# A top-p graph layer in fp32: the second step's candidates in 13 segments of 256 columns instead of 16 of 208

## The chip, the cores and the metric

The kernel runs on one core of one Trainium2 chip. The metric is the device time of one execution in microseconds (us). "TensorE" does the matrix products (PE in the rows, PEld for its weight loads), "VectorE" is DVE, "ScalarE" is ACT, "GpSimd" is POOL, "SyncE" is SP.

## The reference

The input is x (3327 rows of 256 features) and a sparse weight matrix adj (3327 x 3327). Two graph layers follow, each with a layer norm and ReLU before it and x added after it. Only the first matters here. It runs two steps over all rows:

```python
def _adj_from_feats(Xa, W1, W2, W3):
    Q = Xa @ W1
    K = Xa @ W3
    logits = Q @ W2 @ K.T / TAU
    idx = jnp.argsort(-logits, axis=1)
    vals = jnp.take_along_axis(logits, idx, axis=1)
    csum = jnp.cumsum(jax.nn.softmax(vals, axis=1), axis=1)
    k_i = jnp.sum(csum < P_NUC, axis=1) + 1
...
    masked = jnp.where(keep, logits, -jnp.inf)
    return jax.nn.softmax(masked, axis=1)
...
for s in range(2):
    A = _adj_from_feats(Xa, W1, W2, W3)
    Xf, Xb, Xa = Rf @ Xf, Rb @ Xb, A @ Xa
    Z = Z + (Xf @ U1[s] + Xb @ U2[s] + Xa @ U3[s])
```

P_NUC is 0.9 and TAU is 1. Each row of 3327 logits keeps its k_i largest, that is its largest entries up to 0.9 of the softmax mass. Where several entries equal the smallest kept value, only the first of them by column are kept. The second layer is a masked attention and a graph convolution over the same adj.

## The kernel before

Rows go in 26 tiles of 128 (the last has 127 real rows); a row is padded to 3328 columns. The kernel has four stages: projections and setup (to about 80 us), step 0 of the first layer (to about 890 us), step 1 (to about 2180 us) and the second layer (to the end). Only step 1 has segments that the change touches.

Inside a step the four engines run as a pipeline over tiles, each with its own program. Iteration k of the pipeline handles tile k on VectorE, tile k+1's softmax guess on ScalarE and tile k-1's products on TensorE. Each engine's program is `tiles(eng, iteration)` (L285): three iterations written out, then a loop `Fori(1, PAIRS - 2)` with two iterations in its body (tiles 3 to 22), then five written out.

- **TensorE** (L599 to L619): the second half of the logits of tile k+1 (`logits`, L511, matmul L518, 8 chunks of up to 512 columns); transposes of the kept weights `a_buf` of tile k-1 (L473); then in alternation the product of those weights with the features (`a_product`, L540, matmul L484) and the product with adj for tile k (`s_product`, L521, matmul L530, 52 instructions of 512 columns' width in step 1); the products with U (`z_product`, L593); and the first half of the logits of tile k+2. Chunk 4 of the logits waits for `l_copied`, that is until ScalarE has copied chunks 0 to 3 out of the same PSUM banks.
- **ScalarE** (L855 to L878): copies logits chunks out of PSUM (`copy_logits`, L716, all copies are at L677). Its first chunk waits for `a_ready` of the tile that last used the buffer, which VectorE gives at the end of a tile. Then it copies transposed chunks for TensorE and computes the exponentials, the softmax sum and a guess of the cut value in between (L726 to L789). The guess of a tile ends at L787 (`guess_ready`).
- **VectorE** (L1308 to L1329): for tile k it waits for the guess (L1310), makes `targets` (L984 to L990) and a first finer guess (`mass_above`, L977), takes the row maximum of tile k+1 (`row_max`, L1263: L1265, L1267, after a wait for the copied logits), adds two pieces for the tiles before (L1280 to L1305), makes a second finer guess (L977 again), and then
  - `below_guess` (L1023): writes the entries below the guess `hi` into `a_buf`, zeros elsewhere, and sums them;
  - `rank_candidates(step)` (L1027): splits the row into `SEGMENTS[step]` segments, takes the 8 largest entries of each (L1032) into `cand`, keeps in `limit` the largest of the eighth values (L1034), and sorts the candidates eight at a time by MAX8 (L1039) and MATCH_REPLACE8 (L1042), 24 deep in step 0, 48 deep in step 1;
  - `cut_value` (L1045): finds the cut value `tau` by a running sum, counts how many entries equal to it are kept, and raises a flag for a row where `tau` is not above `limit` (L1068), for then a segment may have had more candidates than the eight taken;
  - in step 1 `mark_ties` (L1084): four operations over the candidates (L1088, L1089, L1091, L1094) choose which tied ones stay, and per segment one MATCH_REPLACE8, with the MATCH_VALUE_LOAD that belongs to it, writes a mark of 4.0 into the row at the tied ones that stay (L1099);
  - `keep` (L1103): one pass writes the kept weights to `a_buf` and their sum (L1108 in step 1, L1111 in step 0);
  - `finish` (L1224): if any row of the tile is flagged, `search_exactly` (L1154) runs: 42 halvings, each a full pass at L977 and five short operations, and five times `threshold` (L1114), with three full passes each. At the end L1235 writes 1/kept and gives `a_ready`.
- **SyncE** loads q, adj (832 KB a piece), and rows of x; **GpSimd** copies rows for the U products and applies gamma and beta. Neither has an instruction that depends on the number of segments.

The number of segments is set at one place, and two functions derive their sizes from it:

```python
SEGMENTS = (8, 16)
width, n_cand = NP // segments, 8 * segments
for s in range(segments):
    V.max(cand[:, 8 * s:8 * s + 8], a_buf[:, s * width:(s + 1) * width])
```

`cand` and `cand_left` also serve the second layer: `w_left = (cand_left, cand_tie)` (L148) is written and read at the full 128 columns (L648, L1348), and `hb` (L169) is the first 78 columns of `cand`.

Of the kernel before, what the change touches and what calls it, by code (L numbers as in the profile page):

```python
# [16 lines left out]
P = 128  # L17
# [34 lines left out]
FINE_REACH = (9.1, 21.2)  # L52
LOW = 0.01
DEPTH = (24, 48)
SEGMENTS = (8, 16)


def guess_scales(step):
# [14 lines left out]
def build(nc, x, adj_t, w1t, w2, w3, u_all, wh, wg, rows, gate_bias, out):  # L73
    V = nc.vector
    with ExitStack() as ctx:
        def sb(name, shape, dt=F32):
            return ctx.enter_context(nc.sbuf_tensor(name, shape, dt))
# [63 lines left out]
        f_den = sb("f_den", [P, 1])  # L141
        f_solved = sb("f_solved", [P, 1])
        f_cap = sb("f_cap", [P, 1])
        cand = sb("cand", [P, 8 * SEGMENTS[1]])
        cand_left = sb("cand_left", [P, 8 * SEGMENTS[1]])
        cand_tie = sb("cand_tie", [P, 8 * SEGMENTS[1]])
        cand_rank, cand_val = cand_left, cand
        w_left = (cand_left, cand_tie)  # L148
        ranked = sb("ranked", [P, DEPTH[1]])
# [780 lines left out]
        def _(dve):  # L930
# [96 lines left out]
            def rank_candidates(step):  # L1027

                segments, rounds = SEGMENTS[step], DEPTH[step] // 8
                width, n_cand = NP // segments, 8 * segments  # L1030
# [53 lines left out]
            def mark_ties(par):  # L1084

                segments = SEGMENTS[1]
                width, n_cand = NP // segments, 8 * segments
# [381 lines left out]
```

How the kernel before makes its waits and increments, by code:

```python
        @block.sync  # L306
# [22 lines left out]
            def load_adj(step, k):  # L329
                for half in range(2):
                    piece = 2 * (step * NT + k) + half
                    sp.wait_ge(adj_used, piece + 1)
                    if step == 0:
                        sp.wait_ge(adj_added, piece + 1)
                    sp.dma_start(ring[:, half, :], adj_t[bass.ds(2 * k + half, 1), :, :].rearrange(
                        "a p n -> (a p) n")).then_inc(adj_in[half], 16)
            def load_x_row(t):
                sp.wait_ge(x1_ready, 1 + t)
                sp.dma_start(x_st, x[:, bass.ds(t * D, D)]).then_inc(x_row_in, 16)
            for step in range(2):
                sp.wait_ge(kq_ready, 1 + (step + 1) * NT)
                load_q(step, 0, 0)
                load_q(step, 1, 1)
                if step == 1:
                    sp.wait_ge(adj_added, 2 * NT + 2)
                    sp.wait_ge(l_done, NL * NT)
                    sp.dma_start(u_sb, u_all).then_inc(u_in, 16)
                    sp.dma_start(gamma, rows[:, 0:D]).then_inc(ln_in, 16)
# [2 lines left out]
                def loads(k, par):  # L354
                    if real(k + 2):
                        sp.wait_ge(l_done, NL * (step * NT + k + 1))
                        load_q(step, k + 2, par)
                    if real(k):
                        load_adj(step, k)
                    if step == 1 and real(k - 3):
                        load_x_row(k - 3)
# [567 lines left out]
        @block.vector  # L929
# [406 lines left out]
            dve.wait_ge(late_in, 64)
```

## Time and profile before

| | |
|---|---|
| Median of 3 runs | 2860.47 us (2858.45 to 2863.25) |
| Profiled execution | 2860.14 us, span 2858.2 us |
| TensorE busy | 2701.9 us, 95% |
| VectorE busy | 2185.6 us, 76% |
| ScalarE busy | 1735.7 us, 61% |
| GpSimd busy | 116.6 us, 4% |
| Mean granted clock of TensorE | 0.978 of full speed |

The span is the time from the first to the last instruction of the profiled execution; its own device time is 1.9 us longer. Busy shares are averages over four stages that have different limits, so they are read by stretch. "The chain that ended last" is followed back from the last instruction, at each step to what released it or to the instruction before it on its engine; "DVEq" in it is VectorE's queue, in which an instruction waits behind an earlier one. "Issue" is time for which the trace shows no releaser. The granted clock of TensorE is 2.4 GHz at full speed and 1.2 GHz at the lower of its two levels.

### The profile page before, as it was taken

Reading aid. Unit: us, or ns where it says so; the run is one execution under the profiler, and the core shown is the slowest. Engines: PE = TensorE matmul, PEld = TensorE weight load, DVE = VectorE, ACT = ScalarE, POOL = GpSimd, SP = SyncE. Lnnn points to the kernel's source line nnn. Section 1 sums busy time; section 2 is a strip of 40 time slices with the busy share of each in tenths; the row PEclk is TensorE's granted clock in tenths of the full one; section 3 lists DMA queues with packets and bytes.
Section 4 is the critical chain, followed back from the end, with each engine's and each line's share of the span. In section 5 each row is a group of like instructions: output and inputs, shape, how many; then the busy total and the mean of one; then the engine's idle time right before and its main releaser. Section 6 shows DMA issues by size and latency. Waiting matters only on the chain.

```text
span 2858.2 us, 41212 instructions
## 1 busy us (share of the span) xinstructions
PE 2701.9 (95%) x11968; PEld 1997.0 (70%) x11968; DVE 2185.6 (76%) x5101; ACT 1735.7 (61%) x3180; POOL 116.6 (4%) x170
## 2 busy tenths in 40 slices
PE   6699999999998499999999999999998999999997
PEld 4477777777785266666666666666666888888886
DVE  4678778778775888888988898889982477666773
ACT  4878878888874777777777777778743311111110
POOL 0000000000000001010011101010101000000000
PEclk9899999999998799999999999999999999999999
DMA  1121111111111011111011111111101022222220
GB/s 66 41 74 51 62 64 50 62 63 50 62 61 64 14 38 42 47 34 53 28 54 32 49 32 49 39 42 39 40 28 65 24 79 91 87 77 77 77 79 29
DMA packets 40599, 151.10 MB, mean 53 GB/s; under 512 B 5937, under 2 KB 19696, under 8 KB 40048
## 3 DMA queue, kind: packets, MB, share of 16 engines
q1 hardware_dynamic: 40432, 149.53, 15.2%
q14 instruction: 143, 1.17, 0.1%
q8 instruction: 24, 0.39, 0.1%
HBM read 142.70 MB, written 3.41 MB: 51 GB/s over the span
## 4 chain that ended last, share of the span: by engine, by line
PE 35%; DVE 35%; DVEq 15%; issue 10%; ACT 3%; DMA 1%; ACTq 1%; SPq 0%; POOL 0%; POOLq 0%
PE bank_l L664 10%; PE bank_t L659 10%; DVE cand L1032 6%; DVE a_buf L1023 6%; DVE tops L1267 5%; DVEq L979 5%; PE bank_s L530 5%; DVE a_buf L1099 4%; PE bank_xa L484 4%; DVEq L1234 2%; DVEq L1221 2%; DVE col_part L1242 1%; DVE ranked L1039 1%; DVEq L1244 1%; DVEq L1043 1%
## 5 line engine op out<-in xcount | busy, mean ns | idle before, releaser
L530 PE MATMUL bank_s<-fb,ring 128*128 128x512 f32 x1352 | 619.6, 594 | 0.0
L530 PEld LDWEIGHTS bank_s<-fb,ring 128*128 128x128 f32 x1352 | 252.4, 190 | 244.2 <-issue 234.7
L484 PE MATMUL bank_xa<-xs,tr 128*128 128x256 f32 x1352 | 325.6, 382 | 10.1 <-ACT tr L677 10.1
L530 PE MATMUL bank_s<-xs,ring 128*128 128x257 f32 x1352 | 330.0, 379 | 0.8 <-DMA ring<-in_adj_t 0.8
L484 PE MATMUL bank_xa<-xa,tr 128*128 128x256 f32 x1352 | 321.0, 379 | 0.0
L484 PEld LDWEIGHTS bank_xa<-xa,tr 128*128 128x128 f32 x1352 | 251.9, 189 | 86.3 <-issue 59.8
L659 PE MATMUL bank_t<-fb,e 128*128 128x258 f32 x1352 | 299.0, 380 | 1.3 <-ACT fb L677 1.3
L664 PE MATMUL bank_l<-xa,kq 128*128 128x257 f32 x1352 | 297.9, 379 | 2.1 <-DVE kq L1371 2.1
L914 ACT ACTIVATE a_buf<-a_buf 128x3328 f32<-128x3328 f32 x26 | 77.4, 2977 | 356.0 <-DVE a_buf L1364 356.0
L484 PEld LDWEIGHTS bank_xa<-xs,tr 128*128 128x128 f32 x1352 | 248.1, 189 | 59.4 <-ACT tr L677 28.5
L659 PEld LDWEIGHTS bank_t<-fb,e 128*128 128x128 f32 x1352 | 255.8, 189 | 40.2 <-issue 1.5
L664 PEld LDWEIGHTS bank_l<-xa,kq 128*128 128x128 f32 x1352 | 255.9, 189 | 40.1 <-DVE kq L1371 2.5
L530 PEld LDWEIGHTS bank_s<-xs,ring 128*128 128x128 f32 x1352 | 251.8, 189 | 36.6 <-issue 2.2
L518 PE MATMUL bank_l<-kq,q_st 64*128 64x512 f32 (+1 forms) x624 | 188.3, 614 | 88.8 <-ACT e L677 82.5
L726 ACT ACTIVATE junk_act<-e,shifts 128x3327 int8<-128x3327 f32 x52 | 159.7, 3072 | 139.4 <-DVE shifts L1269 139.4
L768 ACT ACTIVATE junk_act<-e,g_point 128x3327 int8<-128x3327 f32 x78 | 239.5, 3071 | 6.6 <-issue 0.4
L762 ACT ACTIVATE junk_act<-e,g_point 128x3327 int8<-128x3327 f32 x78 | 238.5, 3058 | 0.0
L1032 DVE MAX8 cand<-a_buf 128x8 f32<-128x208 f32 (+1 forms) x624 | 222.7, 433 | 3.8
L677 ACT ACTIVATE e<-bank_l 128x512 f32<-128x512 f32 (+1 forms) x312 | 147.7, 547 | 114.2 <-DVE inv_kept L1235 64.3
L518 PEld LDWEIGHTS bank_l<-kq,q_st 64*128 64x128 f32 x624 | 75.6, 198 | 193.1 <-issue 150.3
L1023 DVE SCALAR_TENSOR_TENSOR a_buf<-e,hi 128x3328 f32<-128x3328 f32 x52 | 191.6, 3684 | 15.1 <-PE bank_l L473 9.6
L977 DVE SCALAR_TENSOR_TENSOR junk<-e,guess 128x3327 uint8<-128x3327 f32 x52 | 191.2, 3678 | 0.4 <-issue 0.4
(217 smaller groups left out, 3910.4 us busy)
## 6 DMA issues: line engine op xcount, KB each, us to landing
ring<-in_adj_t SPq DMA_DIRECT2D x104, 832.0 KB, 4.6
e<-in_adj_t SPq DMA_DIRECT2D x52, 832.0 KB, 5.8
fb<-in_x SPq DMA_DIRECT2D x2, 1664.0 KB, 8.4
q_st<-kq SPq DMA_DIRECT2D x104, 32.0 KB, 3.1
kq<-in_x SPq DMA_DIRECT2D x26, 128.0 KB, 4.3
out<-stage SPq DMA_DIRECT2D x25, 128.0 KB, 1.7
kq<-in_u_all SPq DMA_DIRECT2D x1, 1536.0 KB, 6.6
ring<-in_rows SPq DMA_DIRECT2D x1, 384.0 KB, 3.6
```

What stands on the lines that cost most here:

```text
L484: last = mm(o, t[:, b * P:(b + 1) * P], other, start=start, stop=stop)
L518: mm(tiles_of(l_banks[c % 4], c), q_st[par][part, :], half_tiles(kq[step], c)[part], start=True, stop=True).then_inc(l_done, 1)
L530: last = mm(bank_s[:, 0:width], ring[:, half, b * P:(b + 1) * P], src[:, j * row:j * row + width], start=(j == 0), stop=(j == NT - 1))
L659: last = mm(bank_t[par][:, 0:W], e_buf[par][:, j * P:(j + 1) * P], g_rows[:, j * W:(j + 1) * W], start=(j == 0), stop=(j == NT - 1))
L664: last = mm(bank_l[par][:, 0:D + 1], kq[par][:, j * P:(j + 1) * P], hh[:, j * W:j * W + D + 1], start=(j == 0), stop=(j == NT - 1))
L677: return nc.scalar.activation(dst, src, ACT.Copy, scale=scale)
L726: nc.scalar.activation(junk_act[:, 0:N], e_buf[par][:, 0:N], ACT.Exp, scale=0.5, bias=shifts[par][:, 1:2], accum_out=z_half[:, :])
L762: nc.scalar.activation(junk_act[:, 0:N], e_buf[par][:, 0:N], ACT.Sign, scale=-1.0, bias=g_point[:, :], accum_out=g_sign[:, :])
L768: nc.scalar.activation(junk_act[:, 0:N], e_buf[par][:, 0:N], ACT.Relu, scale=-1.0, bias=g_point[:, :], accum_out=g_relu[:, :])
L977: V.scalar_tensor_tensor(out=junk[:, 0:N], in0=e[:, 0:N], scalar=bound, in1=e[:, 0:N], op0=ALU.is_ge, op1=ALU.mult, accum_out=mass[:, :])
L1023: V.scalar_tensor_tensor(out=a_buf[:, :], in0=e[:, :], scalar=hi[:, :], in1=e[:, :], op0=ALU.is_lt, op1=ALU.mult, accum_out=mass[:, :])
L1032: V.max(cand[:, 8 * s:8 * s + 8], a_buf[:, s * width:(s + 1) * width])
```

## The change

The second entry of `SEGMENTS` becomes 13. In step 1 a segment is then 3328 / 13 = 256 columns wide in place of 208, and there are 104 candidates in place of 128. Step 0 keeps its 8 segments of 416. The three candidate buffers are written as 128 columns outright, the width they had before, since the second layer uses all of it.

```diff
-SEGMENTS = (8, 16)
+SEGMENTS = (8, 13)
...
-        cand = sb("cand", [P, 8 * SEGMENTS[1]])
-        cand_left = sb("cand_left", [P, 8 * SEGMENTS[1]])
-        cand_tie = sb("cand_tie", [P, 8 * SEGMENTS[1]])
+        cand = sb("cand", [P, P])
+        cand_left = sb("cand_left", [P, P])
+        cand_tie = sb("cand_tie", [P, P])
```

## Rows read from the trace of the kernel before

**Rows 1.** The page's chain that ended last, shares of the span by engine.
```profile
PE 35%; DVE 35%; DVEq 15%; issue 10%; ACT 3%; DMA 1%; ACTq 1%; SPq 0%; POOL 0%; POOLq 0%
```
**Rows 2.** Stretches of the span: length, busy us of PE, PEld, DVE, ACT, POOL, clock, DMA.
```profile
1540.00:1840.00 300.00, 295.39 (x1167) 187.35 (x1166) 263.05 (x774) 223.29 (x402) 28.76 (x40) 1.00 0.13 42
```
**Rows 3.** The chain in order of time: start us, us, what; three tiles of the second step.
```profile
1512.09 3.69 DVE a_buf L1023
...
1560.76 3.68 DVE a_buf L1023
...
1606.58 3.68 DVE a_buf L1023
```
**Rows 4.** Timeline of VectorE (last row: ScalarE): start us, us, engine line op.
```profile
97.08 4.04 DVE L1032 MAX8 cand<-a_buf 128x8 f32<-128x416 f32 x8
...
1515.86 4.52 DVE L1032 MAX8 cand<-a_buf 128x8 f32<-128x208 f32 x16
...
1529.58 0.36 DVE L1099 MATCH_REPLACE8 a_buf<-cand,e 128x208 f32<-128x208 f32 x1
...
1534.74 0.36 DVE L1099 MATCH_REPLACE8 a_buf<-cand,e 128x208 f32<-128x208 f32 x1
...
1541.98 0.15 DVE L984 TENSOR_SCALAR tgt<-z 128x1 f32<-128x1 f32 x1 [2.88 <-issue]
...
1547.75 0.07 DVE L1265 MEMSET tops<- 128x8 f32 x1 [0.20 <-issue]
...
1587.98 0.16 DVE L1235 RECIPROCAL inv_kept<-kept 128x1 f32<-128x1 f32 x1
...
1592.65 0.30 ACT L677 ACTIVATE e<-bank_t 128x127 f32<-128x127 f32 x1
```
**Rows 5.** Timeline of TensorE in the second step.
```profile
976.95 2.26 PE L518 MATMUL bank_l<-kq,q_st 64*128 64x512 f32 x5 [40.34 <-ACT e L677]
...
980.51 2.56 PE L473 MATMUL bank_l<-ident,a_buf 128*128 128x128 f32 x12
...
1028.27 1.47 PE L473 MATMUL bank_l<-ident,a_buf 128*128 128x128 f32 x12
...
1075.05 1.47 PE L473 MATMUL bank_l<-ident,a_buf 128*128 128x128 f32 x12
...
1590.36 1.23 PE L518 MATMUL bank_l<-kq,q_st 64*128 64x512 f32 x5 [1.17 <-ACT e L677]
...
1972.02 1.47 PE L473 MATMUL bank_l<-ident,a_buf 128*128 128x128 f32 x12
...
2018.69 1.47 PE L473 MATMUL bank_l<-ident,a_buf 128*128 128x128 f32 x12
```
**Rows 6.** Waits from 940 to 2140 us: total us, times, longest.
```profile
ACT e L677 <- DVE inv_kept L1235: 63.6, 22, 12.5
...
PE bank_l L518 <- ACT e L677: 50.6, 10, 40.3
```
**Rows 7.** VectorE's groups by form over the span: count, busy us, mean ns.
```profile
L977 DVE SCALAR_TENSOR_TENSOR junk<-e,guess 128x3327 uint8<-128x3327 f32 x52 | 191.2, 3678 | 0.4 <-issue 0.4
L1267 DVE MAX8 tops<-e 128x8 f32<-128x3327 f32 x52 | 188.6, 3627 | 3.8
...
L1032 DVE MAX8 cand<-a_buf 128x8 f32<-128x208 f32 x416 | 117.5, 360 | 1.9
L1032 DVE MAX8 cand<-a_buf 128x8 f32<-128x416 f32 x208 | 105.2, 578 | 1.9
...
L1039 DVE MAX8 ranked<-cand_left 128x8 f32<-128x128 f32 x130 | 38.3, 294 | 9.5
...
L1042 DVE MATCH_REPLACE8 cand_left<-ranked,cand_left 128x128 f32<-128x128 f32 x104 | 28.7, 276 | 0.0
...
L1039 DVE MAX8 ranked<-cand_left 128x8 f32<-128x64 f32 x52 | 11.8, 228 | 3.8
...
L1042 DVE MATCH_REPLACE8 cand_left<-ranked,cand_left 128x64 f32<-128x64 f32 x26 | 5.4, 209 | 0.0
```

## The prediction

> **What bounds the kernel now.** The chain that ended last, read first, splits evenly: 35% TensorE, 35% VectorE, 15% VectorE's queue [rows 1]. An average over stages cannot say which engine decides in the second step, the only stage that the change touches. So I read the stretches next. In 300 us from the middle of the second step TensorE is busy 295.4 us and VectorE 263.1 us [rows 2]. TensorE looks full, yet the chain there runs through VectorE: it visits L1023 of each tile, 48.67 and then 45.82 us apart, 94.49 us for two tiles [rows 3]. The long gap holds a pause of 2.88 us at a turn of the loop, between L1235 and L984 [rows 4].
>
> TensorE's own pace shows where nothing holds it: its twelve transposes of a tile (L473) start at 1972.02 and again at 2018.69, 46.67 us apart, and at 1028.27 and 1075.05, 46.78 us [rows 5]. Two tiles cost it 93.3 to 93.6 us, so it is 0.9 to 1.2 us per pair faster than VectorE. The difference appears as one wait per pair, 1.17 us before L518 at 1590.36 [rows 5]. In the whole step there are 10 such waits with 50.6 us, the longest 40.3 us [rows 6]. That one is the filling at the start, when TensorE has no first tile; the other 9 add up to 10.3 us. The path is: VectorE ends a tile (L1235), ScalarE copies the next logits out of PSUM (its wait for L1235 is 63.6 us over 22 times [rows 6]), and only then are the banks free for L518. **So VectorE's end of a tile sets the pace, with TensorE only 1% behind it.**
>
> **What the change removes, part by part.** Per tile of the second step, and VectorE only; no DMA, wait, or order of steps changes, and nothing is moved past SP's or POOL's queues. The three candidate buffers keep their 128 columns, so addresses stay too.
>
> Segment maxima (L1032): 16 instructions of 208 columns take 4.52 us; start to start that is (4.52 - 0.36) / 15 = 0.277 us. The first step shows 416 columns: (4.04 - 0.58) / 7 = 0.494 us [rows 4, 7]. The line between them rises 1.04 ns per column. 256 columns are not in the trace; the ends are 0.277 and 0.494 us, and I take 0.277 + 48 x 0.00104 = 0.327, because the full row of 3327 columns (L1267, 3627 ns) lies on the same line: (3627 - 578) / 2911 = 1.05 ns [rows 7]. 13 x 0.327 = 4.25 in place of 16 x 0.277 = 4.43: 0.18 us less.
>
> Tie marking (L1099): the first MATCH_REPLACE8 starts at 1529.58 and the sixteenth at 1534.74, so a pair with its value load costs 0.344 us [rows 4]. Its slope is that of L1042, (276 - 209) / 64 = 1.05 ns per column [rows 7]. At 256 columns 0.394 us; 13 x 0.394 = 5.12 in place of 5.50: 0.38 us less.
>
> The Trainium skill (Vector Engine (DVE) Microarchitecture Reference, Measured stream behaviour on trn2) gives about 75 ns as the fixed part of an instruction, where the line above leaves 60 ns for L1032; by it, an estimate, the nine instructions that go would save 0.14 us more per tile. No run here has 256 columns yet, and the rows decide the sum.
>
> Narrower candidate list, 104 columns for 128: six MAX8 (L1039) at (294 - 228) / 64 = 1.03 ns per column save 24 x 1.03 x 6 = 0.15 us; five MATCH_REPLACE8 (L1042) 0.13 us; four tie operations (L1088 to L1094) at the same slope 0.10 us, between nothing and 0.2 us if they have another slope [rows 7]. The reduction of L1034 reads 13 in place of 16 elements: nothing.
>
> Sum: 0.18 + 0.38 + 0.38 = **0.94 us per tile**, 0.84 to 1.04 us. VectorE's pair goes from 94.49 to 92.6 us. TensorE's 93.3 to 93.6 us is now the longer one. The work saved is 24 us over 26 tiles, but the time saved ends where TensorE takes over.
>
> **What is late next.** Nothing in between, as far as I can see. TensorE starts the second half of the logits (L518) at some T, and ScalarE ends their copies 2.6 us later (L518 at 1590.36, last copy ended 1592.95 [rows 4, 5]). VectorE's row maximum and all up to L1235 then take 1588.14 - 1547.75 = 40.4 us [rows 4], 39.5 after the change, so it ends at T + 42.1. TensorE wants it 2.2 us ahead of its next L518 (L1235 ends 1588.14, L518 starts 1590.36), at T + 44.5: 2.4 us to spare. A tile with a loop turn needs 48.67 - 0.94 = 47.7 us, ends at T + 89.8 and is wanted at T + 91.2: 1.4 us to spare. VectorE stays ahead by a margin in both halves of the pair.
>
> **The sum in time.** By the waits: 10.3 us go. By the pace: from 1028.27 to 2018.69 there are 21 tiles in 990.4 us; at 46.67 to 46.78 us each they would take 980.1 to 982.4, so 8.0 to 10.3 us go. I take 9.3 us, the middle of this. To it comes the first tile, whose end VectorE alone decides (TensorE stood idle 40.34 us for it [rows 5]): 0.94 us. Together 10.2 us. The end of the second step is on TensorE already and gains nothing of its own; the last layer and the first step (8 segments, unchanged) stay. The profiled execution took 2860.14 us (span 2858.2), 0.33 us less than the median of 2860.47: 2860.1 - 10.2 = 2849.9, by the median **2850.2 us**.
>
> One term around this moves by itself. After the 40 us pause the granted clock is the lower one, 1.2 GHz: twelve transposes take 2.56 us at 980.51 and 1.47 us from 1028.27 on [rows 5]. With L518 (2.26 us at 976.95 against 1.23) these two groups cost 2.1 us once. I take it as unchanged, with nothing and twice as much as ends: -2.1 to +2.1 us. The Trainium skill (TensorE: Matmul & The Clock Gate, What's actually happening) says that the moment of release depends on a window that runs freely beside the kernel, so by it a start 0.94 us earlier need not bring a release 0.94 us earlier; the rows show the two levels, not the cause.
>
> **The rivals.**
> *A row falls back to the exact search: slower.* L1068 raises the flag when tau is not above the eighth value of some segment. A wider segment meets this sooner: for entries that fall anywhere, eight of a row's top ones in one segment are (256/208)^8 x 13/16 = 4.3 times as likely. L977 ran 52 times, twice for each of 26 tiles [rows 7], so not one of the 3327 rows was flagged; each search would add 42. The price per flagged tile: 42 x (3.68 + five short steps of about 0.27) = 211 us, five thresholds of three full passes (3.7 each) and some 2.2 us of short steps = 67 us, about 278 us. VectorE sets the pace, so all of it shows: about 3128 us for one tile. It decides from the first flagged row on. For it: the factor 4.3, and a flag needs one row in 3327. Against: none before. If flagged rows were expected at 0.03 before, they are at 0.13 now; that level is my judgement, the trace has no count of candidates. Chance 0.12.
>
> *The wait shrinks but stays.* If VectorE saves under 0.44 us per tile (9.3 / 21), or its pause of 2.88 us at L984 grows by what it saves, TensorE goes on waiting. Half the saving, 0.47 us per tile, would still do; with a quarter of it 21 x 0.235 + 0.2 = 5.1 us go, 2855 us. For it: the pause has no releaser in the trace. Against: slopes that agree over 64 to 3327 columns. Chance 0.08.
>
> *Nothing at all: TensorE bound already.* Its 98% busy share speaks for it, 2860 us. Against it stand the chain and the nine waits, which TensorE has only behind L1235. Chance 0.02.
>
> **Numbers.** Forecast 0.78: 2850.2 us. Its range: gain 8.0 + 0.8 to 10.3 + 1.0, so 2849 to 2851.7; with the clock term 2846.9 to 2853.8; with the spread of the runs shown (2858.45 to 2863.25, about 2 us either way) and most of the second rival, 2844.5 to 2857. Only the exact search and the tail of the others are left out. This kernel's measurement can tell about 0.2%, 5.7 us, from no change. Faster by more: the forecast with some 0.01 from the second rival, 0.79. Same: the rest of the second and the third, 0.09. Slower: the search, 0.12.
>
> **What would show it.** In the changed profile: L1032 in the second step 13 per tile at about 409 ns each; L1099 likewise at about 409 ns, value loads 338 in place of 416; L1039 of 104 columns at about 270 ns; VectorE's busy time about 24 us less, in the middle 300 us about 258 us. The waits of L518 for ScalarE's copies gone but for the first, of 39.4 us. VectorE in their place waits at L1265 for the copies or at L984 for the guess, and the chain goes through TensorE from 1028 on, with 46.7 us from tile to tile. **Wrong** it would be if L977 ran over 52 times (the search), if the tiles stayed over 47 us apart with L518 still waiting, or if VectorE's pairs got shorter and the second step did not.

## The result and the profile after

The changed kernel takes 2866.89 us (median of 16 runs, 2862.95 to 2869.93), the kernel before 2859.49 us (16 runs, 2856.38 to 2863.25). The ratio is 1.0026, with a 95% interval of 1.0018 to 1.0034: **slower by 7.4 us**, a little more than the 0.2% named as what can be told. The profiled execution took 2869.01 us (span 2867.1).

First the groups of VectorE by form over the span, in the columns of [rows 7] (busy us, mean ns, idle before them):

```profile
L977 DVE SCALAR_TENSOR_TENSOR junk<-e,guess 128x3327 uint8<-128x3327 f32 x52 | 191.2, 3677 | 0.0
...
L1099 DVE MATCH_REPLACE8 a_buf<-cand,e 128x256 f32<-128x256 f32 x338 | 133.6, 409 | 0.0
L1032 DVE MAX8 cand<-a_buf 128x8 f32<-128x256 f32 x338 | 113.0, 410 | 1.9
...
L1039 DVE MAX8 ranked<-cand_left 128x8 f32<-128x104 f32 x130 | 35.1, 270 | 9.9 <-issue 0.4
...
L1042 DVE MATCH_REPLACE8 cand_left<-ranked,cand_left 128x104 f32<-128x104 f32 x104 | 26.2, 252 | 3.0 <-issue 3.0
...
L989 DVE TENSOR_SCALAR f_solved<-top_mass,tgt 128x1 f32<-128x1 f32 x52 | 11.1, 214 | 22.1 <-issue 18.9
```

All counts and durations are those of the forecast: 13 per tile, 409 and 410 ns, 270 ns. L977 stands at 52, so no row fell back to the exact search. The work went, though VectorE's busy time fell by 19.5 us (2185.6 to 2166.1) and not by about 24; this difference was not explained. The last row holds something new: L989, a 0.2 us operation that had no wait before, now has 18.9 us of idle time in front of it for which the trace shows no releaser.

The same stretch as [rows 2], the middle of the second step of the kernel after:

```profile
1540.00:1840.00 300.00, 293.15 (x1159) 185.00 (x1159) 253.68 (x708) 220.15 (x399) 30.46 (x41) 1.00 0.13 42
```

TensorE is busy 293.2 us of 300, 2.2 less than before, and VectorE 253.7, 9.4 less, where some 5 less were forecast. TensorE does less per us, and VectorE does less than the removed work accounts for: something holds both. The waits from 940 to 2150 us (total, times, longest; compare [rows 6]) say what is new:

```profile
PE bank_l L518 <- ACT e L677: 52.3, 10, 38.6
...
ACT e L677 <- DVE inv_kept L1235: 42.8, 10, 11.5
...
DVE tgt L984 <- issue: 27.2, 9, 3.1
...
DVE f_solved L989 <- issue: 18.9, 10, 2.2
...
DVE flag_i L1081 <- issue: 4.5, 10, 0.5
```

TensorE's wait at L518 did not go. Without the filling (38.6 us) nine waits with 13.7 us are left, where there were 10.3. Ten waits at L989 have come, one for each pass through the loop, always in the first of the two iterations in its body. The timeline of VectorE at a turn (start us, us; compare [rows 4]), and, at its head, L989 on the first two passes of the loop, shows where:

```profile
1065.10 0.21 DVE L989 TENSOR_SCALAR f_solved<-top_mass,tgt 128x1 f32<-128x1 f32 x1 [0.44 <-issue]
...
1165.03 0.21 DVE L989 TENSOR_SCALAR f_solved<-top_mass,tgt 128x1 f32<-128x1 f32 x1 [2.19 <-issue]
...
1519.22 4.35 DVE L1032 MAX8 cand<-a_buf 128x8 f32<-128x256 f32 x13
...
1527.46 0.26 DVE L1042 MATCH_REPLACE8 cand_left<-ranked,cand_left 128x104 f32<-128x104 f32 x1 [0.32 <-issue]
...
1532.73 0.41 DVE L1099 MATCH_REPLACE8 a_buf<-cand,e 128x256 f32<-128x256 f32 x1
...
1537.46 0.41 DVE L1099 MATCH_REPLACE8 a_buf<-cand,e 128x256 f32<-128x256 f32 x1
...
1541.72 0.17 DVE L1235 RECIPROCAL inv_kept<-kept 128x1 f32<-128x1 f32 x1
1544.86 0.15 DVE L984 TENSOR_SCALAR tgt<-z 128x1 f32<-128x1 f32 x1 [2.97 <-issue]
1544.92 0.14 DVE L986 TENSOR_SCALAR f_goal<-z 128x1 f32<-128x1 f32 x1
1544.99 0.14 DVE L987 TENSOR_SCALAR f_all<-z 128x1 f32<-128x1 f32 x1
1547.30 0.22 DVE L989 TENSOR_SCALAR f_solved<-top_mass,tgt 128x1 f32<-128x1 f32 x1 [2.17 <-issue]
...
1551.83 0.52 DVE L1005 TENSOR_TENSOR f_den<-f_den,mass 128x1 f32<-128x1 f32 x1
...
1552.72 0.26 DVE L1013 TENSOR_TENSOR guess<-f_num,f_den 128x1 f32<-128x1 f32 x1
...
1581.73 0.19 DVE L1081 TENSOR_REDUCE flag_i<-flag_t 128x1 int32<-128x32 f32 x1 [0.45 <-issue]
```

In the kernel before, the same operations had neither the wait nor the longer durations:

```profile
1542.33 0.21 DVE L989 TENSOR_SCALAR f_solved<-top_mass,tgt 128x1 f32<-128x1 f32 x1
...
1546.87 0.16 DVE L1005 TENSOR_TENSOR f_den<-f_den,mass 128x1 f32<-128x1 f32 x1
...
1547.39 0.16 DVE L1013 TENSOR_TENSOR guess<-f_num,f_den 128x1 f32<-128x1 f32 x1
```

After the known pause at L984 (2.97 us, 2.88 before) three operations run, and then VectorE stands still once more, 2.17 us, ahead of L989. At 1065.10, where the loop is entered from above and not by its branch back, the same instruction pauses 0.44 us; the nine waits after a branch back share the other 18.5 us, 2.05 each. The chain in order of time gives the price (compare [rows 3]):

```profile
1515.46 3.68 DVE a_buf L1023
...
1566.20 3.68 DVE a_buf L1023
...
1611.11 3.68 DVE a_buf L1023
```

The short tile went from 45.82 to 44.91 us: 0.91 less, as forecast. The long tile, with the turn, went from 48.67 to 50.74. The pair went from 94.49 to 95.65, where 94.49 - 1.88 = 92.61 was forecast: 3.04 us came back. The timeline has them all: 2.17 at L989, 0.36 and 0.10 in L1005 and L1013 (0.52 and 0.26 us against 0.16 and 0.16 before), 0.32 at L1042, 0.09 more at L984. TensorE's transposes show what it means for the pace (compare [rows 5]):

```profile
1027.56 1.47 PE L473 MATMUL bank_l<-ident,a_buf 128*128 128x128 f32 x12
...
1594.88 1.23 PE L518 MATMUL bank_l<-kq,q_st 64*128 64x512 f32 x5 [1.52 <-ACT e L677]
...
2027.24 1.47 PE L473 MATMUL bank_l<-ident,a_buf 128*128 128x128 f32 x12
```

21 tiles take 999.7 us, against 990.4 before and 980.1 to 982.4 if TensorE ran free.

### The profile page after: what moved, and what is told of

It is laid out like the page before. It is cut to its first block, busy times and chain, and to the rows that moved or that the text cites. A ratio compares the mean times of both kernels' runs of the same rounds, so it can differ in the third digit from the quotient of the medians.

```text
span 2867.1 us, 40978 instructions
## 1 busy us (share of the span) xinstructions
PE 2706.3 (94%) x11968; PEld 1998.2 (70%) x11968; DVE 2166.1 (76%) x4867; ACT 1735.4 (61%) x3180; POOL 110.6 (4%) x170
## 4 chain that ended last, share of the span: by engine, by line
PE 35%; DVE 34%; DVEq 15%; issue 11%; ACT 3%; DMA 1%; ACTq 1%; SPq 0%; POOLq 0%; POOL 0%
PE bank_l L664 10%; PE bank_t L659 10%; DVE cand L1032 6%; DVE a_buf L1023 6%; DVE tops L1267 5%; DVEq L979 5%; PE bank_s L530 5%; DVE a_buf L1099 4%; PE bank_xa L484 4%; DVEq L1234 2%; DVEq L1221 2%; DVE col_part L1242 1%; DVE ranked L1039 1%; DVEq L1244 1%; PE bank_l L518 1%
## 5 line engine op out<-in xcount | busy, mean ns | idle before, releaser
L484 PE MATMUL bank_xa<-xs,tr 128*128 128x256 f32 x1352 | 325.8, 382 | 10.3 <-ACT tr L677 10.3
L518 PE MATMUL bank_l<-kq,q_st 64*128 64x512 f32 (+1 forms) x624 | 186.6, 609 | 88.9 <-ACT e L677 83.0
L1032 DVE MAX8 cand<-a_buf 128x8 f32<-128x256 f32 (+1 forms) x546 | 218.1, 474 | 3.8
L518 PEld LDWEIGHTS bank_l<-kq,q_st 64*128 64x128 f32 x624 | 74.8, 197 | 191.9 <-issue 147.2
L1023 DVE SCALAR_TENSOR_TENSOR a_buf<-e,hi 128x3328 f32<-128x3328 f32 x52 | 191.6, 3684 | 17.8 <-PE bank_l L473 12.1
L1267 DVE MAX8 tops<-e 128x8 f32<-128x3327 f32 x52 | 188.6, 3627 | 3.8
```

Source lines behind the costliest of these rows:

```text
L484: last = mm(o, t[:, b * P:(b + 1) * P], other, start=start, stop=stop)
L518: mm(tiles_of(l_banks[c % 4], c), q_st[par][part, :], half_tiles(kq[step], c)[part], start=True, stop=True).then_inc(l_done, 1)
L1023: V.scalar_tensor_tensor(out=a_buf[:, :], in0=e[:, :], scalar=hi[:, :], in1=e[:, :], op0=ALU.is_lt, op1=ALU.mult, accum_out=mass[:, :])
L1267: V.max(tops[par][:, :], e_buf[par][:, 0:N])
```

## The theories and the experiments

**Theory A, the place of the loop in the program.** By this theory VectorE's instructions arrive in blocks of 128. At the branch back to the loop's start the block there must be brought again, and that is the pause at L984. If a block ends a few instructions behind the loop's start, the next one is needed before it can have come, and that is the pause at L989. Three things led to it. First, the page's row of the queue that brings code (packets, MB, share), of the kernel before:

```profile
q14 instruction: 143, 1.17, 0.1%
```

and of the kernel after:

```profile
q14 instruction: 152, 1.25, 0.1%
```

There is less code and there are 9 packets more, as many as the loop has branches back. A packet is 1.17 MB / 143 = 8.2 KB. Second, counted in the program as built, the change takes 9 VectorE instructions out of a tile (three MAX8, three value loads, three MATCH_REPLACE8), so 27 out of the three iterations written out ahead of the loop. The loop starts at VectorE's instruction 2426 before and at 2399 after. Third, two short stalls of the kernel after lie 128 instructions apart, at 2404 (L989, 0.44 us on entry) and 2532 (L1081, 0.45 us); between these two the trace, too, records 128 VectorE instructions, drains among them. The end of a block was therefore 106 instructions behind the loop's start before, and is 5 behind it now.

**Theory B, the instructions themselves.** The 256-column forms, or the changed distance between VectorE and ScalarE, make VectorE wait at the turn. Then the place of the loop doesn't matter, and the kernel with 16 segments never has the pause.

To move the loop, instructions named drains were added to VectorE's program once, between step 0 and step 1. They compute nothing and run once; no kernel here leaves work out. N is 27, 6, 101, 128 and 113:

```diff
                 if step == 1:
+                    for _ in range(N):
+                        dve.drain()
                     scale_xb()
```

**13 segments, 27 drains**, so that the loop starts at 2426 as before.

> The changed kernel with 27 drains put into VectorE's program before the second step, where VectorE waits anyway. They move the start of the second step's loop back to the instruction number that it had in the kernel before (13 segments had moved it 27 earlier), and do no work. Theory A (code placement: the changed kernel's new pause of 2.17 us at L989 comes because a block of 128 instructions ends 5 instructions after the loop's start, so that two blocks are fetched one after the other at each turn): the pause at L989 goes, the pause at L984 stays near 2.9 us, two tiles on VectorE take 92.6 us, TensorE's 46.7 us per tile sets the pace, instruction packets fall back from 152 to about 143, and the time is 2848 to 2852 us. Rival B (the pause belongs to the narrower candidates, to another engine's lateness or to a semaphore): placement changes nothing, the pause stays, 2865 to 2870 us (27 drains cost about 2 us or nothing).

**13 segments, 6 drains**: the loop starts at 2405, one instruction past a block's end.

> The same with 6 drains: the loop then starts just behind the end of a block, where it started 5 instructions ahead of it. Theory A: as with 27, 2848 to 2852 us, pause at L989 gone. Rival B: 2865 to 2869 us. A rival within A (the drains themselves help, by their number): clearly less gained than with 27.

**16 segments, 101 drains**: the kernel before, its loop moved to 2527, 5 ahead of a block's end.

> The kernel before, 16 segments, with 101 drains: its loop then starts 5 instructions ahead of a block's end, as in the changed kernel. Theory A: a new pause of about 2.2 us at L989 at each of 10 turns, two tiles on VectorE 94.5 + 2.5 = 97 us, and the time rises by 10 x 2.5 = 25 us to about 2884 us (2876 to 2890). Rival B: 2857 to 2867 us, since the work is as before.

**16 segments, 128 drains**, the control: a whole block, so that nothing moves against the blocks.

> Control for the price of the drains: the kernel before with 128 drains, a whole block, so that the loop stands to the blocks as before. Theory A: pause pattern as before, and the time as before, 2857 to 2868 us (128 drains are up to 8 us if nothing hides them, nothing where VectorE waits). If it goes up like the one with 101, the drains and not the placement are what costs.

**13 segments, 113 drains**: the loop starts at 2512, 20 ahead of a block's end, so the second block is still needed early in each turn, but later than at L989.

> 13 segments with 113 drains: the loop starts 20 instructions ahead of a block's end. It then lies on six blocks per turn, as in the changed kernel, but the first pass of L977 (3.7 us) stands between the start and the block's end. If the number of blocks fetched per turn costs the time: about 152 packets and 2860 us or more. If it is only the nearness of the block's end to the start (the second fetch has nothing to hide behind): about 152 packets all the same, but no pause at L989 and 2848 to 2853 us.

The last two take the loop away from VectorE: `if step in (1,)` with 16 segments, and `if step in (0, 1)` with 13.

```diff
+        def tiles_unrolled(eng, iteration):
+            for k in range(NT + 2):
+                iteration(k, k % 2)
...
-                tiles(dve, iteration)
+                (tiles_unrolled if step in (1,) else tiles)(dve, iteration)
```

> The kernel before, 16 segments, with the second step's iterations written out on VectorE alone in place of its loop, so that no turn is left; the other engines keep their loops. Theory: the pause of 2.9 us per two tiles goes, VectorE's pair falls from 94.5 to about 92 us, under TensorE's 93.3, and the time is that of 13 segments with a well placed loop, 2847 to 2852 us, though no work was saved. Rival (the pause belongs to a wait that stays, or code written out is fetched with pauses of its own, over 0.4 us per block): 2857 us or more.

> 13 segments with both steps written out on VectorE. VectorE's pair in the second step is then about 90 us, 3.5 us under TensorE's. If TensorE is the bound of both steps from here on (in the first step it waits only 0.44 us per tile of 30.5 us), the time is no better than with the well placed loop: 2845 to 2851 us. If VectorE still set the pace somewhere: under 2843 us.

What was measured. Each ratio is against the kernel before on the same chip: 2859.49 us (16 runs) for the first row, 2859.76 us (17 runs) for 27, 6, 101 and 128 drains, 2858.54 us (20 runs) for 113 drains and the two written out. In the last two kernels the same statements stand five lines lower, L518 at L523 and L989 at L994. The last column counts the filling at the step's start, about 40 us, as one wait.

| Kernel | Median us | Ratio (95%) | Code packets | Pause at L989 | Waits of L518 |
|---|---|---|---|---|---|
| after, as it is | 2866.89 | 1.0026 (1.0018 to 1.0034) | 152 | 18.9 us, 10 | 52.3 us, 10 |
| 13 segments, 27 drains | 2849.28 | 0.9966 (0.9954 to 0.9978) | 143 | none | 41.1 us, 1 |
| 13 segments, 6 drains | 2850.54 | 0.9967 (0.9954 to 0.9981) | 143 | none | 41.5 us, 1 |
| 16 segments, 101 drains | 2884.44 | 1.0088 (1.0073 to 1.0103) | 153 | 18.9 us, 10 | 62.2 us, 10 |
| 16 segments, 128 drains | 2859.99 | 1.0004 (0.9995 to 1.0014) | 144 | none | 51.4 us, 10 |
| 13 segments, 113 drains | 2847.91 | 0.9965 (0.9952 to 0.9979) | 153 | none | 41.5 us, 1 |
| 16 segments, step 1 written out | 2852.13 | 0.9977 (0.9968 to 0.9986) | 129 | none | 41.0 us, 1 |
| 13 segments, both written out | 2851.17 | 0.9973 (0.9963 to 0.9983) | 108 | none | 39.8 us, 1 |

Theory A's expectations held, though three medians fell 0.1 to 0.2 us outside the ranges given for them: 113 drains (2848 expected at least) and the two written out (2852 and 2851 at most).

**27 and 6 drains.** The changed kernel with its loop put back to 2426 takes 2849.28 us, 17.6 less than without the drains, though it executes 27 instructions more. Its waits from 940 to 2150 us:

```profile
PE bank_l L518 <- ACT e L677: 41.1, 1, 41.1
...
DVE tgt L984 <- issue: 26.4, 9, 3.1
ACT e L677 <- DVE inv_kept L1235: 24.0, 10, 11.2
...
DVE tops L1265 <- ACT e L677: 17.6, 15, 3.6
```

The pause at L984 is still there, nine times; that at L989 is gone, and with it every wait at L518 but the filling. VectorE now waits at L1265 for ScalarE's copies: it is ahead. Its middle stretch, in the columns of [rows 2], has TensorE busy 298.5 us of 300:

```profile
1540.00:1840.00 300.00, 298.52 (x1161) 188.93 (x1160) 263.73 (x728) 230.20 (x408) 32.10 (x40) 1.00 0.11 39
```

And in its timeline of TensorE 21 tiles take 2005.62 - 1023.21 = 982.4 us:

```profile
1023.21 1.47 PE L473 MATMUL bank_l<-ident,a_buf 128*128 128x128 f32 x12
...
2005.62 1.47 PE L473 MATMUL bank_l<-ident,a_buf 128*128 128x128 f32 x12
```

Six drains, which shift the loop only from 5 ahead of a block's end to 1 past it, do the same within the intervals (0.9967 against 0.9966). A cost of the instructions or of the tiles' size cannot depend on that.

**101 and 128 drains** turn it round: the kernel before, with nothing changed but the place of its loop, gets the pause. Its timeline of VectorE at a turn, 101 drains:

```profile
1551.07 0.15 DVE L984 TENSOR_SCALAR tgt<-z 128x1 f32<-128x1 f32 x1 [3.07 <-issue]
1551.14 0.14 DVE L986 TENSOR_SCALAR f_goal<-z 128x1 f32<-128x1 f32 x1
1551.20 0.14 DVE L987 TENSOR_SCALAR f_all<-z 128x1 f32<-128x1 f32 x1
1553.38 0.21 DVE L989 TENSOR_SCALAR f_solved<-top_mass,tgt 128x1 f32<-128x1 f32 x1 [2.03 <-issue]
```

It comes at the same instruction, with 16 segments of 208 columns, and costs 2884.44 - 2859.99 = 24.5 us, while 128 drains, more in number, cost nothing. That is 2.7 us for each of nine branches back, where VectorE sets the pace already. With 13 segments the same costs 17.6 us; the difference fits the time by which VectorE is ahead there, since that much of a pause is free. **Theory B is out.**

**113 drains** separate the second block from its price. The packets are 153, as many as in the slow versions, since the body again lies on six blocks and not on five; yet the time is that of the best. The timeline of VectorE at its turn:

```profile
1534.66 0.15 DVE L984 TENSOR_SCALAR tgt<-z 128x1 f32<-128x1 f32 x1 [2.79 <-issue]
...
1535.01 0.21 DVE L989 TENSOR_SCALAR f_solved<-top_mass,tgt 128x1 f32<-128x1 f32 x1
...
1535.79 3.68 DVE L977 SCALAR_TENSOR_TENSOR junk<-e,guess 128x3327 uint8<-128x3327 f32 x1
...
1540.80 0.07 DVE L1265 MEMSET tops<- 128x8 f32 x1 [0.56 <-issue]
```

The full pass at L977, 3.68 us, lies ahead of the block's end, and the block comes before it ends; 0.56 us at L1265 in place of 0.20 is what is left. So the number of blocks is not the price. The price is a block's end so near behind the target of a branch back that no long instruction stands between.

**The packets themselves.** The traces also record when each code packet moves, and this shows the blocks directly. In all seven looped kernels, at each of the nine branches back, one packet ends 1.3 to 1.6 us before L984 starts, and the next one starts 0.5 to 0.8 us after L984's start, with or without a pause at L989. Here is the code queue from L984's start to L989's in the kernel after (1544.86 to 1547.30 us), and over the same length behind L984 in the kernel before (1541.98 to 1544.42 us):

```profile
q14 instruction: 1, 0.01, 1.5%
...
q14 instruction: 1, 0.01, 1.1%
```

So the kernel before brings its second block just as early, while it works; it doesn't need it yet. In the kernel after and with 101 drains L989 does need it, and starts 2.2 to 2.5 us behind L984, which is 1.3 to 1.4 us after that packet has ended. The trace doesn't name the engine that a packet is for. But in the version in which no VectorE loop is left, 38 packets come in the 800 us from 1100 on, 4.45 for two tiles of 93.6 us, and two tiles are 571 VectorE instructions, 4.46 blocks of 128.

**Written out.** Without the loop the pause at L984 is gone too. The kernel with 16 segments then has no wait at L518 (here L523) but the filling, and TensorE is full in the middle of the step. That wait, and the stretch in the columns of [rows 2]:

```profile
PE bank_l L523 <- ACT e L682: 41.0, 1, 41.0
...
1540.00:1840.00 300.00, 298.52 (x1173) 189.57 (x1172) 270.79 (x780) 230.22 (x410) 35.18 (x40) 1.00 0.12 39
```

It gains 2858.54 - 2852.13 = 6.4 us with no segment changed. With 13 segments and neither step looped it is 2851.17 us, no better than 27 drains: removing more from VectorE brought nothing once TensorE was the bound. The changed kernel with 113, 27 or 6 drains has the lowest medians, 2847.9 to 2850.5 us, but its intervals overlap each other and those of the two written out, so no order among the five is shown.

## Why the prediction was wrong

It said 2850.2 us (2844.5 to 2857) and faster with 0.79. Step by step:

- **What bounds the kernel:** right. VectorE's end of a tile set the pace, TensorE 1% behind. Both the drained and the written-out kernels show TensorE at 46.8 us a tile as soon as VectorE no longer holds it: 982.4 / 21 = 46.78, where 46.67 to 46.78 was read from [rows 5].
- **The prices:** right. 13 MAX8 take 4.35 us, a pitch of (4.35 - 0.41) / 12 = 0.328 us (forecast 0.327). From the first L1099 to the thirteenth it is (1537.46 - 1532.73) / 12 = 0.394 us, the forecast to the last digit. The short tile saved 0.91 of 0.94 us. The Trainium skill's 75 ns for the fixed part (Vector Engine (DVE) Microarchitecture Reference, Measured stream behaviour on trn2) would have had the nine instructions that go save 0.14 us more per tile; the rows' line held.
- **The search, the main rival for slower:** did not happen; L977 ran 52 times. The kernel is slower for another reason.
- **"No DMA, wait, or order of steps changes" and "Nothing in between": the step that failed.** The forecast put the turn's pauses at no change, and with them the margin at 1.4 us. A second pause came, 2.0 to 2.2 us at L989, and with it 3.04 us a pair; this was late next. I had counted the instructions that go only for their duration, not for the place of those behind them. The 3.04 us fell in the very tile with the turn, so VectorE missed TensorE by about 3.04 - 1.4 = 1.6 us a pair; the wait of L518 at 1594.88 is 1.52. By the pace it is a little more, (999.7 - 982.4) / 9 = 1.9 us per branch back; the 0.4 us between were not located.
- **The rival "its pause of 2.88 us at L984 grows by what it saves":** nearly the right place (three operations further on), and the wrong size. I let it grow by at most what is saved, so that it could not end slower. 3.04 us a pair came back where 1.88 is saved. The line "the pause has no releaser in the trace" was the hint: a pause that I could not explain was a cost that I could not hold fixed.
- **The sum:** for the kernel that I had in mind it was nearly right. With the loop where it had been, the gain is 2859.76 - 2849.28 = 10.5 us (6.3 to 13.2 by the interval); 10.2 were forecast, and so close a meeting is in part luck. The traces place 8.8 to 9.4 us in the second step: from its first L1023 to its last it is 1172.4 us before and 1163.0 to 1163.6 with 113, 27 and 6 drains. Of this, 0.9 us is the first tile, as forecast (43.18 us to the second L1023 before, 42.25 with 27 drains), and 8.0 the pace, the low end of the 8.0 to 10.3 from which 9.3 was taken; their middle would have been 9.15. The misplaced loop takes 17.6 us from it, and 7.4 us too much is the result.

The Trainium skill has pages that I should have weighed (Runtime: NRT & Kernel Launch, Instruction fetch mechanics). They say that an engine's code is refilled in blocks of 16 KiB, 256 instructions, fetched ahead strictly in sequence, and that crossing such a boundary is mostly hidden. In this the traces agree: in the second step's middle, of some five block ends per two tiles at most two show a stall, of 0.3 to 0.5 us. In size they do not: stalls lie 128 instructions apart, and packets are of 8192 bytes. The section also says that a branch to a block not held must wait until it is fetched, which is the pause at L984, but it gives no price; the runs do, 2.8 to 3.2 us, and about 2.0 more if the next end is 5 instructions away.

**Open.** The places of the block ends are inferred from stalls, packets and the program's length; no view shows the engine's place in its code. Placements of 5 and 20 instructions ahead of an end and 1 and 22 past one were run; where between 5 and 20 the price goes was not. From the packets, an estimate: it is gone once what stands ahead of the end lasts some 2.5 us from L984 on, as L977 does; a chain of short instructions was not tried. Why L1005 and L1013 last longer was not explored either.

## What to carry to other kernels

Removing instructions moves all that stand behind them, and where a loop on the pacing engine turns every hundred us, a few positions can be worth more than the work removed: look for an "issue" wait right behind the loop's first instructions, and compare the packet count of the code queue, before crediting or blaming the edit itself. The packet count alone decides nothing: with 113 drains it was 153, at no cost. A pause with no releaser on the pacing engine has to be explained, or priced as free to double, before it is held fixed in a sum. Where it came from the loop's place, 6 or 27 drains ahead of the loop took it away here and turned 7.4 us lost into 9.2 and 10.5 us gained. A long instruction ahead of the block's end covered it with 113 drains; moving one there was not tried.

## What the runs showed that I had not expected

- A branch back in VectorE's loop costs 2.8 to 3.2 us each time (9 or 10 pauses at L984 with 25.4 to 27.2 us in all in every looped version), in a body of 571 or 589 instructions; in straight code a block's end shows at most 0.3 to 0.5 us.
- The second code packet starts 0.5 to 0.8 us behind L984 at every turn, whether it is needed at once or not.
- A block's end 5 instructions behind the target adds 1.96 to 2.19 us at the same instruction that pauses 0.44 us when the loop is entered from above.
- Near it, single short operations last longer too: 0.52 us for L1005 in place of 0.16, in eight of the nine turns of the kernel after.
- 128 drains, run once, cost nothing that could be measured (ratio 1.0004, 0.9995 to 1.0014).
